# A fused ViT layer on one core: split work and key expansion dealt anew over the engines in the kernel's front

### What does this kernel compute?

```python
patches = patchify(x)                                   # (16, 36, 768)
tok = patches @ W_emb + b_emb
h = concat([cls_token, tok], axis=1) + pos_embedding    # (16, 37, 192)

def attn(h):                                            # 12 heads of 16
    q, k, v = (einsum('bnd,hdk->bhnk', h, W) + b for W, b in ((Wq, bq), (Wk, bk), (Wv, bv)))
    s = where(causal, q @ k^T, -inf) * 0.25
    return (softmax(s) @ v).reshape(b, n, 192) @ Wo + bo

def ffn(h):                                             # 8 experts, the best 2 of each token
    vals, idx = top_k(h @ Wr + br, 2)
    gate, up = split(min(h @ Wgu[e] + bgu[e], 7))       # 192 and 192, for each expert e
    down[e] = ((max(up, -7) + 1) * gate * sigmoid(1.702 * gate)) @ Wd[e] + bd[e]
    return sum of softmax(vals) * down[idx]

h = layernorm(h + attn(h))
return layernorm(h + ffn(h))
```

### What does the change do?

- GpSimd starts with all zero fills of the front (`wqk_hi`, `wqk_lo`, `queries`, `values`, `ctx_t`, `sel_sb`). VectorE gives up two of them.
- The embedding weights are split on ScalarE (hi) and VectorE (lo) in four groups of chunks, between the pieces of the input; before, all of it was GpSimd's.
- The query and key weights are rounded on ScalarE, in two instructions; their remainders, and that of the value weights, are GpSimd's.
- The first repetition (`rep[0]`) is ScalarE's, in two halves between the queries; the other two stay on GpSimd.
- The keys are expanded straight from PSUM, bias and mask in one instruction; the copies `all_keys` on ScalarE are gone.
- VectorE makes the small constants (`ident_bf` to `bd_lo`) before the embedding's sums rather than between the tokens' remainders and the keys. The transfer that brings them moves ahead of the fifth chunk of the input.
- ScalarE rounds the first two pieces of the experts' weights behind the queries, not ahead of them.
- TensorE takes the values of pair 0 behind its scores.

```diff
 sync:
             for c in range(CHUNKS):
+                if c == 4:
+                    sp.dma_start(sm[:], small).then_inc(small_in, 16)
                 sp.dma_start(x_raw[:, c, :], x_t[:, c, :]).then_inc(x_in[c], 16)
 ...
-            sp.dma_start(sm[:], small).then_inc(small_in, 16)
 gpsimd:
             pool.memset(wqk_hi[:].bitcast(F32), 0.0).then_inc(pool_zero, 1)
-            for c in range(CHUNKS):
 ...
-                pool.tensor_scalar(we_sb[:, c, 0:D], we_raw[:, c, :], 1.0, 1.0, ALU.mult, ALU.mult)\
-                    .then_inc(we_hi_done, 1)
 ...
-                    pool.tensor_scalar(dst, src, 1.0, 1.0, ALU.mult, ALU.mult).then_inc(wqk_hi_done, 1)
 ...
-            pool.memset(queries[:], 0.0).then_inc(pool_zero, 1)
+            pool.memset(wqk_lo[:].bitcast(F32), 0.0).then_inc(pool_zero, 1)
+            pool.memset(queries[:], 0.0).then_inc(query_zero, 1)
+            pool.memset(values[:, :, :, :, VH * HD:VW], 0.0).then_inc(value_zero, 1)
+            pool.memset(ctx_t[:, :, TOKENS:PADDED], 0.0).then_inc(pool_zero, 1)
+            pool.memset(sel_sb[:].bitcast(F32), 0.0).then_inc(sel_zero, 1)
+            pool.wait_ge(pool_zero, 2)
             for r in range(2):
+                pool.wait_ge(wqk_hi_done, r + 1)
+                pool.tensor_tensor(wqk_lo[:, :, r, :, DB:2 * DB], ..., ALU.subtract).then_inc(wqk_lo_done, 1)
+            pool.wait_ge(wv_hi_done, 1)
+            pool.tensor_tensor(wv_lo[:], wv_raw[:], wv_hi[:].bitcast(F32), ALU.subtract).then_inc(wv_lo_done, 1)
-            for dst, src, (hi, lo) in zip(rep, (h_ahi, h_alo, h_bst), needs):
+            for dst, src, hi, lo in ((rep[1], h_alo, 2, 2), (rep[2], h_bst, 4, 4)):
 ...
 scalar:
+            def embed_weights_hi(n):
+                c0, c1 = WE_GROUPS[n]              # ((0, 1), (1, 2), (2, 4), (4, 6))
+                act.wait_ge(we_first_in if n == 0 else we_in, 16)
+                act.activation(we_sb[:, c0:c1, 0:D], we_raw[:, c0:c1, :], ACT.Copy).then_inc(we_hi_done, 1)
             for c in range(CHUNKS):
+                if c < len(WE_GROUPS):
+                    embed_weights_hi(c)
 ...
+            for r in range(2):
+                act.activation(wqk_hi[:, :, r, :, DB:2 * DB], ..., ACT.Copy).then_inc(wqk_hi_done, 1)
 ...
-            act.wait_ge(emb_done, 4)
-            split_hi_piece(0)
-            split_hi_piece(1)
+            def repeat(half):
+                cols = slice(half * IMAGES // 2, (half + 1) * IMAGES // 2)
 ...
+                act.activation(rep[0][:, cols], view.unsqueeze(2).broadcast_to([P, IMAGES // 2, VH, SEQ]), ACT.Copy)\
+                    .then_inc(rep_hi_done, 1)
             for g in range(QG):
-                act.activation(all_keys[:, g % 2], qk_bank(g, 1), ACT.Identity, ...).then_inc(all_keys_done, 1)
+                if g >= 1:
+                    repeat(g - 1)
                 act.wait_ge(qk_ps, 2 * g + 2)
 ...
+            act.wait_ge(emb_done, 4)
+            split_hi_piece(0)
+            split_hi_piece(1)
 vector:
-            dve.memset(wqk_lo[:].bitcast(F32), 0.0).then_inc(zero_fill, 1)
+            def embed_weights_lo(n):
+                c0, c1 = WE_GROUPS[n]
+                dve.wait_ge(we_hi_done, n + 1)
+                for src, dst in ((slice(0, P), slice(2 * P, 3 * P)), (slice(P, D), slice(D, 2 * P))):
+                    dve.tensor_tensor(we_sb[:, c0:c1, dst], we_raw[:, c0:c1, src],
+                                      we_sb[:, c0:c1, src].bitcast(F32), ALU.subtract).then_inc(we_lo_done, 1)
             for c in range(CHUNKS):
+                if c < len(WE_GROUPS):
+                    embed_weights_lo(c)
 ...
+            (ident_bf, causal_bf, bu1, wr_sb, bd_hi, bd_lo: here, before embedded() and rests())
 ...
-            dve.tensor_tensor(wv_lo[:], wv_raw[:], wv_hi[:].bitcast(F32), ALU.subtract)
-            dve.memset(values[:, :, :, :, VH * HD:VW], 0.0).then_inc(zero_fill, 1)
-            (ident_bf, causal_bf, bu1, wr_sb, bd_hi, bd_lo)
             for g in range(QG):
-                dve.wait_ge(all_keys_done, g + 1)
+                dve.wait_ge(qk_ps, 2 * g + 1)
                 for h in range(QH):
-                    dve.tensor_scalar(keys[:, g, :, h, :], all_keys[:, g % 2], keep, None, ALU.mult)
+                    dve.tensor_scalar(keys[:, g, :, h, :], qk_bank(g, 1), sm[:, bk of g], keep, ALU.add, ALU.mult)
 ...
             for p in range(PAIRS + 1):
-                if p == 0:
-                    value_rows(0)
                 pair_step(p)
-                if 1 <= p < PAIRS:
+                if p < PAIRS:
                     value_rows(p)
 tensor:
-            pair_values(0)
             for p in range(PAIRS + 3):
                 if p < PAIRS:
                     scores(p)
-                if 1 <= p < PAIRS:
                     pair_values(p)
```

More of the change, by code:

```diff
@@ L160, in build_program @@
                 h_bst = sb(proj, "h_bst", [P, TOKENS], F32R)
-                all_keys = sb(proj, "all_keys", [P, 2, PAIRS, SEQ])
             shifted = sb(att, "shifted", [PAIR_TOKENS, 2, SCORES])
@@ L192, in build_program @@
         zeros_done = sem("zeros_done")
-        zero_fill = sem("zero_fill")
         pool_zero = sem("pool_zero")
@@ L197, in build_program @@
         we_hi_done, we_lo_done = sem("we_hi_done"), sem("we_lo_done")
+        query_zero, value_zero = sem("query_zero"), sem("value_zero")
         emb_chunk, emb_done = sem("emb_chunk"), sem("emb_done")
@@ L200, in build_program @@
         wqk_hi_done, wqk_lo_done = sem("wqk_hi_done"), sem("wqk_lo_done")
-        qk_ps, q_done, k_done, all_keys_done = (sem(n) for n in ("qk_ps", "q_done", "k_done", "all_keys_done"))
-        rep_done, v_ps, v_done = sem("rep_done"), sem("v_ps"), sem("v_done")
+        qk_ps, q_done, k_done = sem("qk_ps"), sem("q_done"), sem("k_done")
+        rep_hi_done, rep_lo_done, v_ps, v_done = (sem(n) for n in ("rep_hi_done", "rep_lo_done", "v_ps", "v_done"))
         scores_ps, top_done, shift_done, exp_done = (
@@ L282, in spread_bank @@
             return 7 if 3 <= u < FT and u % 2 else 3
+        WE_GROUPS = ((0, 1), (1, 2), (2, 4), (4, CHUNKS))
         WARM_UP = 9
@@ L339, in _ @@
             pool.memset(wqk_hi[:].bitcast(F32), 0.0).then_inc(pool_zero, 1)
-            for c in range(CHUNKS):
-                if c == 1:
-                    pool.memset(sel_sb[:].bitcast(F32), 0.0).then_inc(sel_zero, 1)
-                pool.wait_ge(we_first_in if c == 0 else we_in, 16)
-                pool.tensor_scalar(we_sb[:, c, 0:D], we_raw[:, c, :], 1.0, 1.0, ALU.mult, ALU.mult)\
-                    .then_inc(we_hi_done, 1)
[L347 to L351, removed]
@@ L353, in _ @@
-            pool.wait_ge(wqk_in, 16)
-            pool.wait_ge(pool_zero, 1)
-            pool.wait_ge(zero_fill, 1)
-            for r in range(2):
-                for w in range(2):
-                    dst = wqk_hi[:, w, r, :, DB:2 * DB]
-                    src = wqk_raw[:, w, r, :].rearrange("p (g c) -> p g c", g=QG)
-                    pool.tensor_scalar(dst, src, 1.0, 1.0, ALU.mult, ALU.mult).then_inc(wqk_hi_done, 1)
-                    pool.wait_ge(wqk_hi_done, 2 * r + w + 1)
-                    pool.tensor_tensor(wqk_lo[:, w, r, :, DB:2 * DB], src, dst.bitcast(F32),
-                                       ALU.subtract).then_inc(wqk_lo_done, 1)
@@ L364, in _ @@
-            pool.memset(queries[:], 0.0).then_inc(pool_zero, 1)
-            needs = ((2, 0), (2, 2), (4, 4))
-            for dst, src, (hi, lo) in zip(rep, (h_ahi, h_alo, h_bst), needs):
+            pool.memset(wqk_lo[:].bitcast(F32), 0.0).then_inc(pool_zero, 1)
+            pool.memset(queries[:], 0.0).then_inc(query_zero, 1)
+            pool.memset(values[:, :, :, :, VH * HD:VW], 0.0).then_inc(value_zero, 1)
+            pool.memset(ctx_t[:, :, TOKENS:PADDED], 0.0).then_inc(pool_zero, 1)
@@ new lines, in _ @@
+            pool.memset(sel_sb[:].bitcast(F32), 0.0).then_inc(sel_zero, 1)
+            pool.wait_ge(pool_zero, 2)
+            for r in range(2):
+                pool.wait_ge(wqk_hi_done, r + 1)
+                pool.tensor_tensor(wqk_lo[:, :, r, :, DB:2 * DB],
+                                   wqk_raw[:, :, r, :].rearrange("p w (g c) -> p w g c", g=QG),
+                                   wqk_hi[:, :, r, :, DB:2 * DB].bitcast(F32), ALU.subtract)\
+                    .then_inc(wqk_lo_done, 1)
@@ L368, in _ @@
+            pool.wait_ge(wv_hi_done, 1)
+            pool.tensor_tensor(wv_lo[:], wv_raw[:], wv_hi[:].bitcast(F32), ALU.subtract)\
+                .then_inc(wv_lo_done, 1)
+            for dst, src, hi, lo in ((rep[1], h_alo, 2, 2), (rep[2], h_bst, 4, 4)):
                 pool.wait_ge(h_hi_done, hi)
-                if lo:
-                    pool.wait_ge(h_lo_done, lo)
+                pool.wait_ge(h_lo_done, lo)
                 view = src[:].bitcast(F32).rearrange("d (s k) -> d s k", s=IMAGES)
@@ L372, in _ @@
                 pool.tensor_scalar(dst[:], view.unsqueeze(2).broadcast_to([P, IMAGES, VH, SEQ]), 1.0, 1.0,
```

(59 more changed lines are left out.)

### Where does the old version spend its time?

One profiled execution on the slowest core, in us unless ns is written; L12 is line 12 of the kernel. 1 busy time (PEld: TensorE's weight loads), 2 busy tenths in 40 slices (PEclk: granted clock), 3 DMA queues, 4 the chain that ended last, 5 costly groups with the idle time before them and its releaser, 6 DMA issues. The chain is left out here.

```text
span 135.6 us, 2670 instructions
## 1 busy us (share of the span) xinstructions
PE 117.5 (87%) x955; PEld 109.3 (81%) x955; DVE 96.9 (71%) x253; ACT 61.2 (45%) x131; POOL 70.3 (52%) x80
## 2 busy tenths in 40 slices
PE   6985899700999999999998999999999999999920
PEld 2584899600999999988887999999999999999810
DVE  5567499999479773967794976696865894644662
ACT  4373258004064674587676642444433342234421
POOL 7899999990039986687530424262422262422000
PEclk9999999975579999999999999999999999999985
DMA  4999800025002534330000000000000000000012
GB/s 95 372 402 317 333 4 7 0 58 154 0 0 46 171 107 116 106 106 0 5 0 0 0 7 0 0 0 0 5 0 0 0 0 7 0 0 0 0 58 76
DMA packets 4158, 8.66 MB, mean 64 GB/s; under 512 B 442, under 2 KB 1418, under 8 KB 4146
## 3 DMA queue, kind: packets, MB, share of 16 engines
q1 hardware_dynamic: 4146, 8.50, 19.8%
HBM read 8.04 MB, written 0.45 MB: 63 GB/s over the span
## 5 line engine op out<-in xcount | busy, mean ns | idle before, releaser
L417 POOL TENSOR_TENSOR hid_lo<-hid,hid_hi 128x256 fp32r<-128x256 f32 (+1 forms) x22 | 17.9, 816 | 36.7 <-ACT hid_hi L541 35.4
L550 ACT ACTIVATE glu<-bank,sm 128x256 f32<-128x256 f32 (+1 forms) x24 | 12.1, 507 | 30.2 <-PE bank L1115 30.2
L814 DVE TENSOR_SCALAR up<-bank,bu 128x256 f32<-128x256 f32 (+1 forms) x24 | 12.5, 522 | 13.4 <-PE bank L1115 13.4
L389 POOL TENSOR_TENSOR experts_lo<-stage,experts_hi 128x704 fp32r<-128x704 f32 x12 | 20.3, 1698 | 2.3 <-ACT experts_hi L473 2.1
L1161 PE MATMUL bank<-experts_hi,hid_hi 128*128 128x192 f32 (+1 forms) x60 | 16.2, 270 | 0.3 <-DVE hid_lo L841 0.3
L1161 PE MATMUL bank<-experts_hi,hid_lo 128*128 128x192 f32 (+1 forms) x60 | 16.2, 270 | 0.0
L1161 PE MATMUL bank<-experts_lo,hid_hi 128*128 128x192 f32 (+1 forms) x60 | 16.2, 270 | 0.0
L1115 PE MATMUL bank<-h_ahi,experts_hi 128*128 128x256 f32 (+1 forms) x48 | 14.9, 311 | 0.6 <-ACT glu L550 0.6
L1115 PE MATMUL bank<-h_bst,experts_lo 128*128 128x256 f32 (+1 forms) x48 | 14.3, 298 | 0.0
L1115 PE MATMUL bank<-h_bst,experts_hi 128*128 128x256 f32 (+1 forms) x48 | 14.3, 297 | 0.0
L1115 PE MATMUL bank<-h_ahi,experts_lo 128*128 128x256 f32 (+1 forms) x48 | 14.3, 297 | 0.0
(11 more groups left out here) (162 smaller groups left out, 341.6 us busy)
## 6 DMA issues: line engine op xcount, KB each, us to landing
stage<-w_experts SPq DMA_DIRECT2D x12, 352.0 KB, 3.1
x_raw<-x_t SPq DMA_DIRECT2D x6, 296.0 KB, 5.5
we_raw<-w_emb SPq DMA_DIRECT2D x1, 480.0 KB, 3.9
wqk_raw<-w_qk SPq DMA_DIRECT2D x1, 384.0 KB, 6.7
out<-result SPq DMA_DIRECT2D x2, 192.0 KB, 2.0
sm<-small SPq DMA_DIRECT2D x1, 271.5 KB, 7.1
sel_raw<-sel SPq DMA_DIRECT2D x1, 240.0 KB
wv_raw<-w_v SPq DMA_DIRECT2D x1, 192.0 KB, 7.5
```

What stands on the lines that cost most here:

```text
L389: pool.tensor_tensor(experts_lo[:, lot, cols], stage[:, k % STAGES, :], experts_hi[:, lot, cols].bitcast(F32), ALU.subtract).then_inc(spli ...
L417: pool.tensor_tensor(hid_lo[:, r, 0:n], hid[:, r, 0:n], hid_hi[:, r, 0:n].bitcast(F32), ALU.subtract).then_inc(hid_lo_done, 1)
L550: act.activation(glu[:, u % RING, 0:n], bank[GATE_BANK[u % 2]][:, 0:n], ACT.Gelu_apprx_sigmoid, bias=sm[:, COL["bg"][0] + t:COL["bg"][0] + ...
L814: dve.tensor_scalar(up[:, r, 0:n], bank[UP_BANK[u % 2]][:, 0:n], bu1[:, t:t + 1], LIMIT + 1.0, ALU.add, ALU.min).then_inc(up_done, 1)
```

### How fast was the old version?

| what | before |
|---|---|
| time, median of 3 runs | 137.65 us (136.97 to 137.78) |
| the profiled execution's own time; its span | 137.44 us; 135.6 us |
| TensorE matmul busy | 117.5 us (87% of the span) |
| VectorE busy | 96.9 us (71%) |
| GpSimd busy | 70.3 us (52%) |
| ScalarE busy | 61.2 us (45%) |

### What was expected?

The prediction took VectorE's late key expansions, which stop TensorE before its first scores, to hold the kernel. Scores at 26.8 us gain 7.0 us, the clock 0.7, upstream nothing: 130.0 us, range 127.8 to 132.2.

### What happened to the run time?

Run time went down by 4.3%.

131.7 us (median, 130.89 to 132.34) against 137.64 us before: a ratio of 0.957, with an interval of 0.954 to 0.961, or 5.9 us less. The profiled execution took 130.89 us, with a span of 129.1 us; that of before had 135.6 us.

What follows compares the result with a forecast made beforehand.

Steps and rivals of the forecast that it cites:

- What held the kernel: Before first scores: VectorE's late key expansions stop TensorE 7.4 us; the kernel ends as much earlier as attention starts, 7.0 us.
- The change takes the constants, the value weights' remainder and the zero fill out of that place: On VectorE ahead of the key expansions: with this work gone and PSUM read group by group, expansions start earlier.
- 4.9 us of expansions then end near 26.2 us: Key expansions on VectorE: start some 4 us before TensorE is through, take 4.9 us, end near 26.2 us.
- Upstream I count nothing: Embedding, before the tokens: weights come a little earlier, VectorE makes constants before the sums beside GpSimd; no gain counted.
- The clock: First scores to first transposition: shorter stop leaves TensorE's clock whole, about 6.6 us where 7.35 lay; 0.7 us more.

### Why was the prediction right, and where its terms were off?

- **What held the kernel.** The prediction said that TensorE's stop of 7.4 us ahead of the first scores was VectorE's doing, and that the kernel would end as much earlier as the scores. Right: the scores came 5.49 us earlier (7.0 forecast), the experts' loop 6.50, the span is 6.5 us shorter, and from the experts' first matmul to the end it is 67.8 us in both kernels. 130.0 us was forecast, 131.7 measured.

- **The main cause.** Before the change the twelve key expansions came late because VectorE's work between the tokens and the keys ran from SBUF to SBUF beside GpSimd's long instructions, and several pieces of it were held up by them: the seven instructions on the constants took 5.9 us there (22.93 to 28.80 us), and 1.3 us (12.90 to 14.23) when they alone were moved ahead of the sums, next to short instructions of GpSimd; `bu`, of 12 elements, took 1.52 us and 0.15. Two parts of the change together take the keys out of this: the constants ahead of the embedding's sums, and keys expanded straight from PSUM. With these two alone in the old kernel it took 133.06 us against 137.71, 4.65 of the 5.9 us. The rest of the change brings the first scores from 30.19 to 28.27 us and the time to 131.7. It was not split further; the traces show that without it the value weights' remainder and a zero fill still stood between tokens and keys (3.1 us from one to the other, 1.0 us after the whole change). The Trainium skill (SBUF — State Buffer, "Who interferes with whom") has VectorE and GpSimd share one pair of ports to SBUF, which a VectorE instruction needs when it fetches one SBUF tensor through both of its ports, or when it reads two while the GpSimd instruction reads SBUF; the pair is held for a whole instruction, and the later one is fully blocked. The traces agree, with 1.8 us for an expansion from SBUF beside GpSimd and 0.36 us without.

- **"The change takes the constants, the value weights' remainder and the zero fill out of that place."** The prediction counted the constants' part as time freed on VectorE, without GpSimd in the sum. By itself the constants' move freed little: with only the constants moved, the kernel took 137.0 us (135.59 at best). In the profiled execution, of 137.38 us, the tokens' remainders took 3.34 us beside GpSimd's repetitions and the twelve expansions 8.03 us, and the first scores came 0.16 us earlier; a low clock in the embedding (0.50 at 16 to 18 us) had a part in that, as it brought the tokens late. Undone in the changed kernel, the move cost 3.1 us (134.77 us); in the traces the scores start 1.2 us later, and the steps behind them, at a granted clock of 0.50, take 2.0 us longer. The number forecast was near because the change also reads the keys from PSUM, where GpSimd did not hold them: 6.01 to 6.02 us for the twelve in every kernel that reads them there. The prediction counted on PSUM only for an earlier start, so that part was luck.

- **"4.9 us of expansions then end near 26.2 us."** Mis-sized: out of PSUM the twelve took 6.02 us and ended at 28.12. The prediction took the duration of the copies' expansions, from SBUF, and in these 4.9 us one expansion of 1.77 us that GpSimd held up. They could start, as it said, some 4 us before TensorE was through (22.10 against 26.41 us). The Trainium skill (VectorE: DVE Perf Modes, "Why PSUM operands drop a tier") says that an operand in PSUM rules out the mode in which both ports fetch one tensor. The traces agree: an expansion takes 0.58 us out of PSUM and 0.36 us out of SBUF when nothing stands beside it. The slower one is the one that is not held up.

- **"Upstream I count nothing."** Mis-sized too: the tokens were ready 1.22 us later (21.13 against 19.91). The embedding was quicker, but the constants ahead of the sums ran beside GpSimd's remainders of the query and value weights, and the first sum came at 15.81 us. With these constants on ScalarE it came at 13.18 and the first scores at 26.46. The later tokens and the 1.1 us of longer expansions together brought the end of the keys 1.9 us behind the forecast of 26.2. The forecast had ScalarE's last queries end behind the keys, near 26.5; they ended at 27.82, ahead of the keys at 28.12, and so the first scores missed the forecast of 26.8 by 1.5 us and not by 1.9.

- **The clock.** Forecast: kept whole, 0.7 us more. Right in kind: the granted clock was 1.00 behind the stop of 1.9 us in the profiled execution, and first scores to first transposition took 6.0 us, not 6.6; about 1 us was left of the gain by the third transposition. In the old kernel, with TensorE kept busy through its stop, the clock alone was worth 1.7 us (135.9 us). The median lies 0.8 us above the profiled execution: two of the four executions had a mean clock of 0.977 in place of 0.987 and took 131.87 and 132.34 us, but one with 0.988 took 131.54, so the clock is not all of it. With the remaining stop filled by matmuls on zeros the kernel took 131.11 us, with an interval that overlaps, so how much of the 0.8 us that stop explains stays open.

### What carries over to other kernels?

When a chain on VectorE looks long, look at what GpSimd does in the same microseconds before moving anything: an instruction on 12 elements that takes 1.5 us here and 0.15 us there is not busy but held up, and moving its neighbours away can bring the next one into the same collision. Let the critical steps read PSUM even if each is slower; clearing GpSimd's long instructions out of that stretch is the other way, which was not tried here by itself. And take an early stop of TensorE as two costs, the stop and the clock behind it: a step that shortens the way into the stop, but not the stop, can be given back by the clock.

### What did the runs show of the hardware that was not expected?

- A VectorE instruction on 12 elements per partition took 1522 ns beside a GpSimd instruction of 1.48 us that began with it, and 154 ns in the kernel after the change; an expansion of 296 elements from SBUF to SBUF 1.8 us beside GpSimd and 0.36 us without it. The same expansion out of PSUM kept its pace (6.01 to 6.02 us for twelve, in the five kernels that have it) beside a GpSimd repetition, a copy and subtractions.
- Shorter work ahead of a stop gave hardly a shorter attention in the profiled execution: with the constants on ScalarE the scores started 1.8 us earlier, TensorE's stop was 2.1 us in place of 1.9, the granted clock was 0.62 and 0.53 in the two 2 us stretches around the scores, and the first transposition was 0.14 us earlier. The one execution of that kernel with a mean clock of 0.987 took 129.43 us, the other three, with 0.973 to 0.975, 130.79 to 131.67.
- The granted clock fell to 0.50 behind a stop of TensorE of 2.07 us (the constants moved alone in the old kernel, in the embedding) and stayed at 1.00 behind one of 1.9 us (after the change) and one of 1.57 us (the old kernel's embedding). Each is one profiled execution; executions of the same kernel differ in their clock (0.947 to 0.976 with the constants moved alone).
